# Staged chunks of the first attention step worked whole in both slots, and the last pass adding its rows two chunks back

## The edit

On DVE the staged chunks of the first attention step are worked in one piece of 14 columns in both slots. ACT accordingly runs one exponential for such a chunk, in a new function `staged_chunk`. In pass e, `rows_of_e` starts with two chunks alone, and then adds the rows of chunk c-2 (of its own slot) between the statistics and the scales of chunk c; before, it added the rows of chunk c-1 behind the scales of chunk c.

```diff
--- before.py
+++ after.py
@@ -1198,13 +1198,18 @@
             turn_copy(2)
             root(2)
 
-            def raw_chunk(table, c, s, then=None):
+            def raw_chunk(table, c, s):
 
                 for _ in PIECES[s]:
                     exps()
-                if then is not None:
-                    turn_copy(CH, TR_OF[then])
                 store_raw(seats(table, 0, c), s, AW)
+
+            def staged_chunk(c, s, last=False):
+
+                exps()
+                if not last:
+                    turn_copy(CH, TR_OF[1 - s])
+                store_raw(seats(alt_d, 0, c), s, AW)
 
             def step_end():
 
@@ -1228,9 +1233,9 @@
             turn_copy(CH, TR_OF[0])
             with act.Fori(SPLIT // 2, NCH // 2 - 1) as i:
                 for s in (0, 1):
-                    raw_chunk(alt_d, 2 * i + s, s, 1 - s)
-            raw_chunk(alt_d, NCH - 2, 0, 1)
-            raw_chunk(alt_d, NCH - 1, 1)
+                    staged_chunk(2 * i + s, s)
+            staged_chunk(NCH - 2, 0)
+            staged_chunk(NCH - 1, 1, True)
             step_end()
             with act.Fori(1, K2 // 2) as n:
                 step_d(even_d, 2 * n)
@@ -2383,15 +2388,14 @@
                     v.tensor_copy(chn[:, 1, :], cols(s2E, c))
                     v.tensor_copy(chn[:, 2, :], cols(pen, c)).then_inc(dve_step, 1)
                     dve.wait_ge(dve_step, nth())
-                    for j0, j1 in PIECES[s]:
+                    for j0, j1 in PIECES[0] if late else PIECES[s]:
                         if late:
-                            if j0 == 0:
-                                dve.wait_ge(staged_loaded[s], r_staged[s].more(32))
+                            dve.wait_ge(staged_loaded[s], r_staged[s].more(32))
                         elif j0 == 0:
                             dve.wait_ge(gathered[s], r_gat[s].more(16 * j1))
                         else:
                             dve.wait_ge(gathered_rest, r_rest.more(16 * (j1 - j0)))
-                        attention_piece(c, s, j0, j1, PARTS if s == 0 else [(j0, j1)], late)
+                        attention_piece(c, s, j0, j1, PARTS if s == 0 or late else [(j0, j1)], late)
 
                 def attention_piece(c, s, j0, j1, parts, late):
                     n = j1 - j0
@@ -2402,7 +2406,7 @@
                     if first:
                         if not late:
                             dots(g[:, j0:j1, :], n)
-                        elif j0 == 0:
+                        else:
                             dve.wait_ge(conv_ready, r_conv.more(1))
                             two = HP[:, 2 * s:2 * s + 2, 0:CH].rearrange("p h (q k) -> p q h k", k=2)
                             v.tensor_copy(g[:, :, D:D + 2].rearrange("p (q h) k -> p q h k", h=2), two).then_inc(dve_step, 1)
@@ -2564,18 +2568,19 @@
             def rows_of_e(c, s, before=None):
 
                 spread_of(xcols(c), CH)
+                if before is not None:
+                    add_rows(before, s)
                 scales_of(c, s)
-                if before is not None:
-                    add_rows(before, 1 - s)
 
             fresh()
-            rows_of_e(0, 0)
-            with dve.Fori(0, NCH // 2 - 1) as i:
+            for s in (0, 1):
+                rows_of_e(s, s)
+            with dve.Fori(1, NCH // 2) as i:
                 fresh()
-                rows_of_e(2 * i + 1, 1, 2 * i)
-                rows_of_e(2 * i + 2, 0, 2 * i + 1)
-            rows_of_e(NCH - 1, 1, NCH - 2)
-            add_rows(NCH - 1, 1)
+                for s in (0, 1):
+                    rows_of_e(2 * i + s, s, 2 * i + (s - 2))
+            for s in (0, 1):
+                add_rows(NCH - 2 + s, s)
             for s in (0, 1):
                 dve.wait_ge(seats_stored["e"][s], FIRST + 16 * NCH // 2)
             v.tensor_copy(idxC[:, :], idxA[:, :]).then_inc(dve_step, 1)
```

## The computation

```python
# L2: K = 8 attention steps
for k in range(K):
    s1 = h @ w_src
    s2 = h @ w_dst
    e = leaky_relu(s1[src] + s2[dst])
    a = edge_softmax(e, dst, n)
    h = segment_sum(h[src] * a[:, None], dst, n)
    th = th + h * temp[k + 1]
x = x + th
# L3: norm and relu first, then 10 propagation steps
h = maximum(layernorm(x), 0.0)
out = w[0] * h
for step in range(10):
    h = segment_sum((h * src_norm[:, None])[src], dst, n) * dst_norm[:, None]
    out = out + w[step + 1] * h
x = x + out
```

## Baseline

| | us |
|---|---|
| median of 3 runs | 8901.41 (8898.13 to 8901.96) |
| the profiled execution, its own time | 8896.84 |
| its span in the profile | 8895.2 |
| busy in it: DVE | 5429.6 |
| busy in it: POOL | 5699.5 |
| busy in it: ACT | 822.5 |
| busy in it: PE | 1683.2 |

### Profiler output for the unedited kernel

One profiled execution on the slowest core, in us unless ns is written; L12 is line 12 of the kernel. 1 busy time (PEld: TensorE's weight loads), 2 busy tenths in 40 slices (PEclk: granted clock), 3 DMA queues, 4 the chain that ended last, 5 costly groups with the idle time before them and its releaser, 6 DMA issues.

```text
span 8895.2 us, 64216 instructions
## 1 busy us (share of the span) xinstructions
PE 1683.2 (19%) x7784; PEld 1228.7 (14%) x7784; DVE 5429.6 (61%) x18685; ACT 822.5 (9%) x2015; POOL 5699.5 (64%) x5754
## 2 busy tenths in 40 slices
PE   5744214210255405520022101000000000000000
PEld 1233203210144304410022101000000000000000
DVE  6687427658788744357778788655554564444520
ACT  0011101100022161100000000000004100000000
POOL 5767767645766647757677573566640576777777
PEclk8755555555555555555555555555555555555555
DMA  7044213210254523653434313143322122433310
GB/s 245 2 99 98 59 20 97 59 31 5 67 128 124 109 91 98 217 156 93 136 103 111 73 46 75 47 42 44 41 30 66 44 59 46 40 43 43 34 26 19
DMA packets 1197881, 660.28 MB, mean 74 GB/s; under 512 B 1057323, under 2 KB 1070560, under 8 KB 1195204
## 3 DMA queue, kind: packets, MB, share of 16 engines
q10 hardware_dynamic: 880608, 373.78, 15.4%
q0 software_dynamic: 174720, 155.54, 11.9%
q1 hardware_dynamic: 142436, 129.95, 4.9%
HBM read 236.69 MB, written 425.58 MB: 74 GB/s over the span
## 4 chain that ended last, share of the span: by engine, by line
POOL 35%; DVE 30%; issue 20%; DMA 8%; ACT 3%; POOLq 1%; PE 1%; DVEq 1%; ACTq 1%; SPq 0%
POOL G L574 15%; POOL look L574 7%; DVE G L2130 5%; POOL pair L574 4%; POOL seatmap L578 4%; POOL out L578 3%; DVE st L1596 3%; ACT wide_block L1143 2%; DVE G L2120 1%; DMA G<-tab,idxs 1%; DVE xm L1613 1%; DVE wide_block L1617 1%; POOL wide_block L574 1%; PE TR L1297 1%; DVE xm L1626 1%
## 5 line engine op out<-in xcount | busy, mean ns | idle before, releaser
L574 POOL DMA_INDIRECT G<-tab,idxs x1260 | 1319.3, 1047 | 452.3 <-issue 357.0
L574 POOL DMA_INDIRECT look<-flagtab,idxs x588 | 625.1, 1063 | 206.2 <-issue 170.0
L574 POOL DMA_INDIRECT X<-in_x,dst_gat x392 | 422.7, 1078 | 196.5 <-issue 124.2
L574 POOL DMA_INDIRECT G<-alt_e,idxs x420 | 439.7, 1047 | 150.4 <-issue 120.2
L1287 PE MATMUL TR<-w4T,shared 128*128 128x64 f32 x2356 | 492.0, 404 | 156.1 <-ACT shared L1007 156.1
L1287 PEld LDWEIGHTS TR<-w4T,shared 128*128 128x128 f32 x2356 | 478.6, 314 | 248.9 <-issue 248.9
L574 POOL DMA_INDIRECT pair<-lookup,idxs x392 | 410.8, 1048 | 140.0 <-issue 116.0
L578 POOL DMA_INDIRECT seatmap<-vals,idxs x392 | 409.6, 1045 | 140.7 <-issue 116.5
L574 POOL DMA_INDIRECT G<-alt_d,idxs x392 | 403.8, 1030 | 138.8 <-issue 115.0
L1596 DVE BATCH_NORM_STATS2 st<-xin 128x6 f32<-128x64 f32 x3136 | 419.2, 211 | 97.1 <-issue 47.5
L1304 PE MATMUL HP<-ident,tcar 128*64 128x128 f32 (+1 forms) x21 | 8.6, 410 | 2422.3 <-DVEq L1521 2411.6
(11 more groups left out here) (528 smaller groups left out, 7617.5 us busy)
## 6 DMA issues: line engine op xcount, KB each, us to landing
tab<-wide_block ACTq DMA_DIRECT2D x294, 448.0 KB, 3.8
tab<-rowsB ACTq DMA_DIRECT2D x98, 448.0 KB, 4.1
xin<-tab SPq DMA_DIRECT2D x84, 448.0 KB
raw<-G ACTq DMA_DIRECT2D x84, 448.0 KB
xin<-in_x SPq DMA_DIRECT2D x56, 448.0 KB, 5.0
tab<-wide_block ACTq DMA_DIRECT2D x2, 12544.0 KB, 55.1
out<-shared ACTq DMA_DIRECT2D x56, 448.0 KB, 5.8
staged<-wide_block SPq DMA_DIRECT2D x20, 1120.0 KB, 5.6
```

The lines of the kernel that those rows point to most:

```text
L574: pool.indirect_dma_start(to, None, table, bass.IndirectOffsetOnAxis(ap=index, axis=0), bounds_check=bound, oob_is_err=False).then_inc(s, 16)
```

## Measured

The kernel now needs 1.2% less time.

| | before | changed |
|---|---|---|
| median | 8901.68 us (8898.13 to 8905.93, 4 runs) | 8791.56 us (8786.55 to 8796.20, 4 runs) |
| profiled execution, own time | 8896.84 | 8789.35 |
| its span | 8895.2 | 8787.7 |

The changed kernel takes 0.9876 of the time, with a 95% interval of 0.9859 to 0.9893. It is faster by 1.24%, 110 us, where 109.7 us and 8789 us were forecast.

What follows compares the result with a forecast made beforehand. The bound changes by stage: DVE's queue in the staged stretch, DVE and ACT taking turns in pass e. 15.3 + 94.4 = 109.7 us off gives 8787.1 by profile, 8791.7 by median; 8789 taken, range 8782 to 8797, widened to 8779 to 8807.

Steps and rivals of the forecast that it cites:

- The staged chunks: First attention step's staged stretch: each whole odd chunk takes 13.38 us, 3.06 less; 15.3 us over five.
- All of it goes on to the next step: End of the staged stretch: POOL and DVE's end-of-step work follow it, so the whole 15.3 us is passed on.
- Cover of ACT's copies: Odd staged chunk: ACT's copies end some 1.6 us before the store behind them is wanted.
- Pass e: First to last rows of pass e take 154.6 us in place of 248.97, 94.4 us less.
- ACT's queue sets the pace in pass e: Pass e: ACT's queue, at pass a's 5.73 us a chunk, is longer than DVE's work per chunk.
- DVE's leg: Pass e, DVE's work from one `scaled` to the next: 4.7 and 5.2 us, 0.5 us or more to spare.
- The wait of DVE for rows: Pass e: DVE's waits for ACT's rows fall from 119 us to some 20 or 30.
- Half in lockstep: Rival, 5%: ACT's next rows in pass e still wait for add and scales; gain 64 us, time about 8817.
- The staged part gives nothing: Rival, 5%: odd staged chunk shortens but the next even one waits for products; 8802.4 us, or 8807.
- POOL takes it back: Rival, 2%: both stretches shorten but a later POOL-bound stage takes the time back; 8897 to 8901 us.
- A rule by which only the busiest engine counts: Weighed against whole-kernel totals, POOL busiest: an edit to DVE and ACT gives 0, time stays at 8897.

Runs made afterwards that it cites:

- the third experiment: Changed kernel with one alteration in pass e: the add stands ahead of the scales but adds rows of chunk c-1; 8905.76 us, ratio 1.0005 to the kernel before.

## Looking back

### Why the prediction was right

The mechanism came out as forecast in both places. That the gain agrees within 1 us is luck in part: pass e gave 1.3 us more than its term, 2.5 us were given back that the forecast had at nothing, and executions of one kernel differ by 10 us.

- **The staged chunks**, 15.3 us forecast: 15.2 in the profile of the stretch. "All of it goes on to the next step" was too much: some 2.5 us are given back before pass e begins. The even chunk's own rows, worked whole, were the right price for the odd one (13.38 forecast, 13.39 measured).
- **Cover of ACT's copies**, some 1.6 us forecast: they end at 5475.17 + 1.13 = 5476.30 and the store leaves at 5477.96, 1.66 later. They begin 6.3 us into the odd chunk, a little earlier than the 7 forecast. The products are ready at 5479.59, 2.6 us ahead of the next chunk, as forecast.
- **Pass e**, 94.4 us forecast: 95.7. The term was undersized by 1.3 us: I took pass a's mean of 5.73 us a chunk; in pass e a chunk took 5.70 on average over the loop (5.81 and 5.59), and 153.25 over the 27 in place of 154.60.
- **ACT's queue sets the pace in pass e**: the runs without adds and with the store taken off ACT show it from both sides.
- **DVE's leg**, 4.7 and 5.2 us forecast: 5.05 and 5.47 where it could be seen by itself. This was the mis-sized part: I left out the 0.36 us between the statistics and the add, and took 0.56 us for the loop's turn, which is 0.42 here (5.47 less 5.05). The spare was 0.4 us on average (0.54 and 0.34 in turn) and not "0.5 or more"; it sufficed. The wait of DVE for rows, forecast at 20 or 30 us, is 29.2.
- **The rivals.** Half in lockstep: ACT did not wait for `var_ready` once in the loop. The staged part gives nothing: excluded by the run of that part alone and by its copies, 117.6 us from first to last. POOL takes it back: excluded for pass e by the run of that part alone; of the staged part's 15.2 us some 2.5 were taken back, whether by POOL isn't shown. A rule by which only the busiest engine counts would have said 0; the measured time decides for reading the stretch by itself. Taking the busiest engine of the stretch would not do either: in pass e that was ACT (138.80 us), and none of its instructions got shorter (139.28).
- One sentence ahead of the prediction is inexact: in pass a DVE's wait for `scaled` starts with the third chunk, so at chunk c it is for the rows of c-2. Pass a had the distance of two already, which is why its pace could be carried over to pass e; the third experiment shows what a distance of one costs.

### What to carry to other kernels

Where two engines' busy times add up to the length of a stretch, and each waits for the other once a turn, the stretch is a loop through both. Look for the one instruction that closes it: here an add that nobody needed soon stood ahead of the statistics that the other engine was waiting for. Let it lag by as many turns as there are buffers, and check the length of each engine's leg by itself, since the longer one is the new pace and the shorter one says how much more can be had.

Where the same loop stands elsewhere in the program in the form that the change would make, its rows are a better price than a sum of instructions.

### What the runs showed that I had not expected

SP starts ten loads of 448 KB, in rows of 64 values, around the beginning of pass e. Started back to back in the changed kernel, the first two took 0.38 and 0.74 us to start and the other eight 2.04 to 2.67 each. In the kernel with stores from SP, where the last nine were some 5 us apart with a row store started ahead of each, they took 0.43 to 0.45. No run tells the spacing from what else was under way. The first row is from the changed kernel (two starts of 2.05 us), the second from the one with stores from SP.

```profile
6679.22 4.13 SPq L548 DMA_DIRECT2D wide_block<-staged  x2
```

```profile
6679.60 0.43 SPq L550 DMA_DIRECT2D shared<-staged  x1
```

ACT's root costs 0.2 us of its queue when it is not behind a wait. With the wait for its own `scaled`, the store and the loop's turn in front of it, the gap from the last column to the next chunk's first was 0.85 to 1.07 us (5.59 or 5.81 less 4.74); without them it was 0.1 (4.83 less 4.73), since the root's record begins 0.1 us before that of the last column ends (6732.73 against 6728.10 + 4.73).
